# Softmax reciprocals regrouped through DRAM and VectorE instead of through TensorE and ScalarE

## What was changed

The two transposes on TensorE and ScalarE's copy of them are gone. VectorE writes the reciprocals once (128x8). SyncE stores them to DRAM in slot 1 behind the product, and loads them in slot 5 in four DMAs, one for each head, so that partition h*32+n holds, for each of four row blocks and two tiles, the reciprocal of row n of the block. In the next burst VectorE makes a block transpose with a broadcast input, which gives the layout of the heads, and multiplies. The v product's output has two buffers in bank 6 now. The last four products take the steps in earlier slots, the very last one all of them in its own burst. Two output pieces at the end have other slots.

```diff
-            pieces += pieces_of(b, OUT, run(at + 110, 3, 3) + run(at + 118, 3, 3) + run(at + 124, 2, 2) +
+            pieces += pieces_of(b, OUT, run(at + 110, 3, 3) + run(at + 118, 3, 3) + run(at + 126, 2) + run(at + 129, 1) +
                                 run(at + 131, 1, 1))
...
+PROMPT, LAST = PRODUCTS_ALL - NP // G, PRODUCTS_ALL - 1
...
+def rec_stored_at(u):
+    return [n for n in product_at(1, u) if n < LAST] + [n for n in product_at(0, u) if n == LAST]
+
+
+def moved_at(u):
+    return ([n for n in product_at(5, u) if n < PROMPT] + [n for n in product_at(2, u) if PROMPT <= n < LAST] +
+            [n for n in product_at(0, u) if n == LAST])
+
+
+def normalised_at(u):
+
+    return ([n for n in product_at(PAIR, u) if n < PROMPT] + [n for n in product_at(4, u) if PROMPT <= n < LAST] +
+            [n for n in product_at(0, u) if n == LAST])
+
+
+def heads_split_at(u):
+
+    return ([n for n in product_at(PAIR + 2, u) if n < PROMPT] + [n for n in product_at(5, u) if PROMPT <= n < LAST] +
+            [n for n in product_at(1, u) if n == LAST])
...
+        rec_dram = nc.dram_tensor("rec_dram", [P, PAIR], F32, kind="Internal").ap()
...
+        rec_one = sb("rec_one", [P, PAIR])
+        rec_moved = sb("rec_moved", [P, PAIR])
...
-        heads_out, rec_out = ps[:, 6, 0:2 * P], ps[:, 6, 2 * P:4 * P]
+        heads_out = [ps[:, 6, 0:2 * P], ps[:, 6, 2 * P:4 * P]]
...
+        def rec_moves():
+
+            moved = rec_moved[:].rearrange("p (j t) -> p j t", j=ROWS4)
+            return [(moved[h * HD:(h + 1) * HD], rec_dram[:, 2 * h:2 * (h + 1)].rearrange("(j n) t -> n j t", n=HD)) for h in range(HPG)]
...
+            def store_rec(n):
+
+                sp.wait_ge(s_rec, n + 1)
+                if n:
+                    sp.wait_ge(s_moved, 16 * len(rec_moves()) * n)
+                sp.dma_start(rec_dram, rec_one[:]).then_inc(s_rst, 16)
+
+            def move_rec(n):
+
+                sp.wait_ge(s_rst, 16 * (n + 1))
+                if n:
+                    sp.wait_ge(s_rt, n)
+                for to, one in rec_moves():
+                    sp.dma_start(to, one).then_inc(s_moved, 16)
...
-                for n in product_at(6, u):
+                for n in product_at(PAIR + 6, u):
                     if n < DIRECT:
                         store_heads(n)
...
-                for n in product_at(2, u):
+                for n in heads_split_at(u):
                     heads_split(n)
...
             def times_v(n):
 
                 g = n // 4
-                if n:
-                    pe.wait_ge(s_norm, n)
+                if n >= 2:
+                    pe.wait_ge(s_norm, n - 1)
...
-            def turn_rec(n):
-                pe.wait_ge(s_rec, n + 1)
-                for j in range(2):
-                    mm = pe.transpose(rec_out[:, j * P:(j + 1) * P],
-                                      rec_rep[:, j * HPG:(j + 1) * HPG].rearrange("p h d -> p (h d)"), ident[:])
-                mm.then_inc(s_rt, 1)
...
-            def copy_rec(n):
-                act.wait_ge(s_rt, n + 1)
-                if n:
-                    act.wait_ge(s_olo, n)
-                act.copy(o_norm[:], rec_out).then_inc(s_rc, 1)
...
-                dve.tensor_tensor(rec_rep[:], nonzero[:].unsqueeze(2).to_broadcast([P, PAIR, HD]),
-                                  rec_sum[:].unsqueeze(2).to_broadcast([P, PAIR, HD]), ALU.mult).then_inc(s_rec, 1)
+                dve.tensor_tensor(rec_one[:].rearrange("p (h t) -> p t h", h=HPG), nonzero[:].rearrange("p (t h) -> p t h", h=HPG),
+                                  rec_sum[:].rearrange("p (t h) -> p t h", h=HPG), ALU.mult).then_inc(s_rec, 1)
+
+            def turn_rec(n):
+
+                dve.wait_ge(s_moved, 16 * len(rec_moves()) * (n + 1))
+                if n:
+                    dve.wait_ge(s_norm, n)
+                dve.transpose(rec_rep[:], rec_moved[:].unsqueeze(2).to_broadcast([P, PAIR, HD])).then_inc(s_rt, 1)
...
                 dve.wait_ge(s_pv, n + 1)
-                dve.wait_ge(s_rc, n + 1)
-                dve.tensor_tensor(o_norm[:], heads_out, o_norm[:], ALU.mult).then_inc(s_norm, 1)
+                dve.wait_ge(s_rt, n + 1)
+                if n:
+                    dve.wait_ge(s_olo, n)
+                dve.tensor_tensor(o_norm[:].rearrange("p (t j n) -> p t j n", t=2, j=ROWS4),
+                                  heads_out[n % 2].rearrange("p (t j n) -> p t j n", t=2, j=ROWS4),
+                                  rec_rep[:].rearrange("p (j t) n -> p t j n", t=2), ALU.mult).then_inc(s_norm, 1)
...
+                for n in normalised_at(u):
+                    if n < LAST:
+                        turn_rec(n)
                 for n in product_at(0, u):
                     if n % NP < NT // 2:
                         adj_sums(n // NP, n % NP)
                     reciprocals(n)
+                    if n == LAST:
+                        turn_rec(n)
...
-                for n in product_at(0, u):
+                for n in normalised_at(u):
                     normalise(n)
```

More of the change, by code:

```diff
@@ L271, in adj_attention_block @@
         s_rec, s_rstep = sem("rec_ready"), sem("rec_step")
-        s_rt, s_rc = sem("rec_turned"), sem("rec_copied")
+        s_rst = sem("rec_stored")
+        s_moved, s_rt = sem("rec_moved_to_heads"), sem("rec_turned")
         s_pv1, s_pv = sem("first_chunks_read"), sem("heads_ready")
@@ L509, in _ @@
                     load_adj(u // HPG + 2)
+                for n in rec_stored_at(u):
+                    store_rec(n)
+                for n in moved_at(u):
+                    move_rec(n)
                 if u == 2:
@@ L741, in times_v @@
                     for h in range(HPG):
-                        mm = pe.matmul(ps[h * HD:(h + 1) * HD, 6, 0:2 * P],
+                        mm = pe.matmul(heads_out[n % 2][h * HD:(h + 1) * HD, :],
                                        v_sb[:, g // 2 % VH, c, (g % 2) * P + h * HD:(g % 2) * P + (h + 1) * HD],
@@ L864, in _ @@
                 for n, part, parts, kind, g, i in parts_at(u):
-                    if kind == "z":
-                        piece(n, part, parts, kind, g, i)
-                for n in product_at(0, u):
[L868 to L871, removed]
+                    piece(n, part, parts, kind, g, i)
         @block.scalar
@@ L949, in _ @@
                     copy_turned(w)
-                for n in product_at(0, u):
-                    copy_rec(n)
         @block.vector
```

## The computation

```python
h = jnp.maximum(_layernorm(x, axis=-1), 0.0)
q, k, v = (split_heads(h @ W.T) for W in (Wq, Wk, Wv))     # B, H, N, hd
a = jnp.einsum('bhnd,bhmd->bhnm', q, k) * scale + (adj + adj)[:, None]
row_nonzero = jnp.any(a != 0, axis=-1, keepdims=True)
a = jnp.where(row_nonzero, a, -jnp.inf)
p = jax.nn.softmax(a, axis=-1)
p = jnp.where(jnp.isnan(p), 0.0, p)
o = jnp.einsum('bhnm,bhmd->bhnd', p, v)
x = x + o.transpose(0, 2, 1, 3).reshape(B, N, D) @ Wo.T
```

## Where the time went without the edit

| | before |
|---|---|
| device time, median of 3 | 2715.72 us (2715.61 to 2716.84) |
| profiled execution, its time and its span | 2716.93 us, 2714.8 us |
| TensorE (PE) busy, share | 2678.1 us, 99% |
| VectorE (DVE) busy | 2196.5 us, 81% |
| ScalarE (ACT) busy | 1991.5 us, 73% |
| GpSimd (POOL) busy | 734.0 us, 27% |
| chain that ended last | PE 95%, DMA 1%, DVE 1%, ACT 1% |
| PE idle before the transposes of the exponentials (L727) | 9.7 us in all, 4.5 us of it ended by ScalarE's copies |
| PE, two transposes of the reciprocals (L752) | 128 times, 56.1 us of busy records |
| PE, eight transposes of one unit (L727) in the timeline | 1.04 us |
| ACT, copy of the turned reciprocals (L916) | 128 times, mean 373 ns |
| DVE, block transpose of 128x256 from PSUM (L1026) | 32 times, median 440 ns |
| DMA packets | 269,980, mean rate 193 GB/s |
| granted TensorE clock | 0.999 |

### Profiler output for the unedited kernel

The page is one execution under the profiler, slowest core; times in us unless marked ns, Lnnn a source line. Parts: engine busy times, 40 slices in busy tenths (PEclk is TensorE's granted clock), DMA queues, the critical chain, the costliest instruction groups (busy, mean ns, idle before and its releaser), DMA issues.

```text
span 2714.8 us, 60459 instructions
## 1 busy us (share of the span) xinstructions
PE 2678.1 (99%) x23360; PEld 2160.1 (80%) x23360; DVE 2196.5 (81%) x4149; ACT 1991.5 (73%) x3545; POOL 734.0 (27%) x1062
## 2 busy tenths in 40 slices
PE   7999999999999999999999999999999999999998
PEld 6787788888878888888888788887887888878776
DVE  6888878878888888888788877887878888788886
ACT  5777777777777777777777777777777777777774
POOL 3413224222332223322232232323224132141100
PEclk9999999999999999999999999999999999999999
DMA  6966467695676865768657685677766677666662
GB/s 211 294 176 194 139 185 210 174 263 158 179 220 172 243 174 176 210 191 242 177 167 206 203 238 156 186 197 216 210 179 185 189 223 205 176 183 173 183 190 78
DMA packets 269980, 524.56 MB, mean 193 GB/s; under 512 B 21377, under 2 KB 109441, under 8 KB 267649
## 3 DMA queue, kind: packets, MB, share of 16 engines
q1 hardware_dynamic: 269696, 520.70, 67.6%
HBM read 399.51 MB, written 121.11 MB: 192 GB/s over the span
## 4 chain that ended last, share of the span: by engine, by line
PE 95%; DMA 1%; DVE 1%; ACT 1%; issue 1%; SPq 0%; POOL 0%; POOLq 0%; DVEq 0%
PE ps L727 32%; PE ps L717 17%; PE ps L742 17%; PE ps L780 13%; PE ps L791 7%; PE ps L816 7%; PE ps L752 2%; PE ps L804 1%; PE ps L799 1%; PE ps L840 1%; DMA q_stack<-q_split 0%; DMA o_in<-o_split 0%; DVE probT L973 0%; DVE prob L963 0%; ACT prob L880 0%
## 5 line engine op out<-in xcount | busy, mean ns | idle before, releaser
L963 DVE CUSTOM_DVE_ANT_0 prob<-ps,adj_sb 128x1024 f32<-128x1024 f32 x1024 | 1252.1, 1223 | 267.2 <-PE ps L717 256.4
L880 ACT ACTIVATE prob<-prob,neg_max 128x1024 f32<-128x1024 f32 x1024 | 1180.6, 1153 | 133.5 <-DVE neg_max L963 132.2
L727 PEld LDWEIGHTS ps<-ident,prob 128*128 128x128 f32 x8192 | 942.9, 140 | 173.8 <-issue 41.2
L727 PE MATMUL ps<-ident,prob 128*128 128x128 f32 x8192 | 1069.6, 273 | 9.7 <-ACT probT L889 4.5
L973 DVE COPY probT<-ps 128x512 f32<-128x512 f32 x1024 | 703.9, 687 | 197.5 <-PE ps L742 132.7
L889 ACT COPY probT<-ps 128x512 f32<-128x512 f32 x1024 | 598.1, 584 | 234.0 <-PE ps L727 132.6
L717 PE MATMUL ps<-k_stack,q_stack 128*128 128x512 f32 x2048 | 658.4, 402 | 2.8 <-DMA q_stack<-q_split 2.0
L742 PE MATMUL ps<-probT,v_sb 128*32 128x256 f32 x8192 | 468.6, 381 | 0.0
L780 PE MATMUL ps<-hT_hi,w_proj 128*128 128x512 f32 x1024 | 437.5, 433 | 0.0
L742 PEld LDWEIGHTS ps<-probT,v_sb 128*32 128x32 f32 x8192 | 253.1, 110 | 200.3 <-issue 46.4
L717 PEld LDWEIGHTS ps<-k_stack,q_stack 128*128 128x128 f32 x2048 | 356.3, 189 | 59.6 <-DVE neg_max L963 2.9
(11 more groups left out here) (86 smaller groups left out, 1738.2 us busy)
## 6 DMA issues: line engine op xcount, KB each, us to landing
adj_sb<-in_adj SPq DMA_DIRECT2D x256, 512.0 KB, 4.2
q_stack<-q_split SPq DMA_DIRECT2D x252, 256.0 KB, 6.2
k_stack<-k_split SPq DMA_DIRECT2D x124, 512.0 KB, 8.3
k_split<-kf SPq DMA_DIRECT2D x63, 512.0 KB, 5.4
q_split<-qf SPq DMA_DIRECT2D x63, 512.0 KB, 6.4
w_proj<-w_split SPq DMA_DIRECT2D x62, 512.0 KB, 5.6
o_split<-o_hl SPq DMA_DIRECT2D x120, 256.0 KB, 6.7
x_ln<-in_x SPq DMA_DIRECT2D x116, 256.0 KB, 6.1
```

What stands on the lines that cost most here:

```text
L727: mm = pe.transpose(ps[:, 4 + half, c * P:(c + 1) * P], prob[:, u % DEEP, (4 * half + c) * P:(4 * half + c + 1) * P], ident[:])
L880: act.activation(prob[:, u % DEEP, :], prob[:, u % DEEP, :], ACT.Exp, bias=neg_max[:, n % 2, u % PAIR:u % PAIR + 1], scale=-1.0, accum_out ...
L963: dve.tensor_tensor_reduce(prob[:, u % DEEP, :], ps[:, 2 * (u % 2):2 * (u % 2) + 2, :].rearrange("p h m -> p (h m)"), adj_sb[:, tile % 2, ...
```

## On the chip

About level: a run takes 0.18% less time than it did.

| | before | changed |
|---|---|---|
| device time, median of 20 | 2715.66 us (2713.53 to 2718.92) | 2710.45 us (2707.26 to 2717.8) |
| ratio, 95% interval | | 0.9982 [0.9975, 0.9989] |
| span of the profiled execution | 2714.8 us | 2705.4 us |
| PE busy / ACT busy / DVE busy | 2678.1 / 1991.5 / 2196.5 us | 2660.1 / 1943.9 / 2202.0 us |
| DMA packets | 269,980 | 362,144 |

The change is worth 5.2 us (0.18%), not the 27 us forecast. The profiled execution of the changed kernel took 2707.26 us, the shortest of the 20; so the waits that its trace shows are fewer than those of a typical run. The runs also scatter over 10.5 us, where those of before scatter over 5.4 us.

A forecast was written before the change was run, and what follows sets the result against it. TensorE was taken to bound the kernel: 2715.7 us, less 29 us for the transposes removed from the bursts, plus 1 us for copy waits and 1.5 us at the end, gave 2689 us, range 2680 to 2704 us.

The forecast's parts named there:

- What bounds the kernel: Whole span: TensorE bounds it, busy 99%, so time taken from its queue in a burst should come off the span.
- The saving in the bursts: Each of 128 bursts on TensorE loses two identity transposes, 0.20 to 0.26 us: 26 to 33 us, taken as 29 us.
- TensorE's waits for the copies of the turned exponentials: Behind the burst: the wait for copies was to take back perhaps 1 us.
- What VectorE and ScalarE get: Behind the product: VectorE's block transpose, 0.44 us, fits in its 1.58 us idle; ScalarE loses a copy of 0.37 us.
- The step that failed: Sum of the forecast: beside 1 us for copy waits, only the end was charged, 1.5 us; nothing for DMAs between bursts.
- The rival: DMA queue: 640 tiny packets a burst raise load from 68% to some 88%, q_stack loads late, about 2730 us; slower 0.07.
- The end: After the last reciprocals: store and loads 5 to 6 us, then 2 us; moved output piece fills most; charged 1.5 us.

## Review

### Why the prediction was wrong

A gain of 27 us was forecast, and 5.2 us came. Two terms of the sum explain it: what the change frees in the bursts is 7 to 8 us smaller than taken, and the DMAs that replace it, which stood in the sum with nothing but the end, cost 14.4 us. The second is the main cause.

- **What bounds the kernel: right.** TensorE was said to bound it. Without the regrouping DMAs the kernel took 2696.0 us as against 2715.7 us, and this gain is about the sum of the steps by which TensorE's bursts moved together (21.3 us from the first to the last), less 1.1 us at the end.
- **The saving in the bursts: mis-sized.** A burst (64 matmuls with v) lost two transposes on TensorE. Their price was put at 0.20 us, by the distance between starts, to 0.26 us, by a quarter of the 1.04 us of eight other transposes; for 128 bursts 29 us was taken. The timeline gives 4.56 us from the start of a burst to the next transposes before and 4.39 us after, 0.17 us; without the DMAs the median step from one burst to the next is 0.17 us too. The distance between starts was the better reading. Even 0.20 us left out that the matmul behind has to take over the change from the burst (0.34 us to the next start instead of 0.31 us). Some bursts have nothing between them and the next unit's transposes, and they gain nothing at all: TensorE waits there for VectorE's copy anyway. With the regrouping DMAs left out TensorE's waits for the copies of the turned exponentials (probT) still rose from 6.0 us to 10.5 us, where 1 us was charged. In the last graph four bursts in a row had steps of 0.04, -0.01, 0.01 and -0.03 us. The timeline of one of them, before and then after:

```profile
2600.55 0.44 PE L752 MATMUL ps<-ident,rec_rep 128*128 128x128 f32 x2
...
2600.82 1.33 PE L727 MATMUL ps<-ident,prob 128*128 128x128 f32 x8
```

```profile
2588.62 0.66 PE L778 MATMUL ps<-ident,prob 128*128 128x128 f32 x4
...
2589.57 0.66 PE L778 MATMUL ps<-ident,prob 128*128 128x128 f32 x4 [0.30 <-DVE probT L1003]
```

  Without the reciprocals' transposes the first four start earlier, and the second four wait for the copy. From the first to the last burst the kernel without the DMAs gained 21.3 us (2624.0 us to 2602.7 us).
- **What VectorE and ScalarE get: right.** VectorE's block transpose took 0.44 us, VectorE's busy time rose by only 5.5 us, and ScalarE's fell by 47.6 us. The rise of the waits for copies has the cause just named.
- **The step that failed: the DMAs were taken to cost nothing but the end.** This is the main cause of the outcome. With the store, the four loads and their waits the kernel took 2710.45 us, without them 2696.0 us, which lies in the forecast range: they give back 14.4 us of 19.7 us. The prediction named late q_stack loads (the queries of the next head group, 256 KB each) as the danger and set it aside for their slack and the small size of the pieces. But in the step from the first to the second head group of a graph these loads are issued three slots before they are needed, at the first such place in a stretch where the queue is full (a share of 1.01 to 1.09 in each 5 us, against 67.6% in the mean), and TensorE already waited 2.0 us for them once. In the changed kernel it waited four times, 6.1 us, in its fastest run. With the DMAs left out one wait of 0.9 us remained. Of the 10.8 us between these two traced runs the q_stack waits are 5.2 us, a lower clock behind one of them 1.6 us, more wait for the copies of probT 1.1 us (1.0 us of it behind one burst, where VectorE had stood idle 0.66 us for the four small loads), a wait for o_in (the heads' output, loaded for the output product) 0.8 us, and the end 1.2 us.
- **The rival: its mechanism was right, its size wrong.** Late q_stack loads were forecast as the way to 2730 us, at 0.11 us a packet, by which the queue's share would go from 68% to 88%. It went to 69.0%, and no sum led from the 88% to 2730 us. In the queue's mean share the packets are cheap; they cost where a load has little slack.
- **Of what the 14.4 us consist.** The DMAs with nothing waiting for data took 2704.4 us, 8.4 us more than none; 1.9 us of that lie ahead of the first burst, so the DMAs cost about 6.5 us (5.8 us between the bursts of its trace). Five DMAs of 32 bytes in their place took 2699.76 us, so the packets are part of it and the number of DMAs another; one load instead of four took 2702.24 us, and only 0.5 us of that gain lay between the bursts, so SyncE's issue time is at most a small part. SyncE's wait for the reciprocals alone cost 1.4 us, with overlapping intervals. The way through DRAM at the end costs 1.2 us (18.7 us from the last burst against 17.5 us without DMAs). That leaves about 5 us that only DMAs and waits together bring; a store moved one slot later, which made SyncE wait 57.9 us for its landing, cost another 6.9 us, which suggests that the two add up on each other. Some of the 14.4 us, and so perhaps of these 5 us, goes with the clock: the mean granted clock was 0.999 in all five runs without the DMAs, and in the changed kernel 0.999 in six runs, 0.998 in seven and 0.997 in seven, whose median was 2713.0 us against 2708.7 us of the other thirteen. An estimate from these: the changed kernel's mean lies 0.001 lower, and 0.001 of 2710 us is 2.7 us at full clock, so 2 to 3 us of the 14.4 us. How much of the 5 us is the wait for the landing, in runs slower than the profiled one, stays open.
- **The end: half right.** The last reciprocals' way through DRAM and two moved output pieces were charged with 1.5 us. The store and loads were put at 5 to 6 us, and VectorE got the loads 5.0 us after it wrote the reciprocals. In all the traces show a loss of about 2.5 us: the lead over the kernel before was 11.9 us at the burst near 2626 us and 9.4 us at the end. Without the DMAs the lead fell by 1.4 us in the same stretch, with the same moved pieces; the rest, 1.1 to 1.2 us, is the way through DRAM.

In the Trainium skill, "DMA: Bandwidth & Descriptors", section "Rules for kernel authors", transfers under 64 KB are mostly overhead and should be coalesced. The runs agree in part: five DMAs of 32 bytes for each product cost 3.8 us by the medians, but one load of 4 KB in place of four of 1 KB gained only 2.2 us, of which 1.6 us lay ahead of the first burst.

### What to carry to other kernels

When work is moved from the engine that bounds a kernel to DMAs, their price need not show in bytes or issue time. Here most of what could be counted was how much later the tightest load behind them in the same program landed (5.2 of 10.8 us); find that load and its slack in the stretch where the queue is full, not in the mean share. Compare a wait with the kernel before at the same place: one of the changed kernel's four waits for q_stack had been there all along. Price an instruction that is taken out by start distances in its own place, with its successor's, and look for the bursts in which its engine waits anyway. And a kernel with the suspected DMAs left out and all other work kept tells in one run how much they cost.

### What the runs showed of the hardware

- A wait of TensorE for q_stack was sometimes followed by a lower clock, and sometimes not. Windows of the changed kernel and then of the one before (stretch, its length, busy us of PE, PEld, DVE, ACT and POOL, then the granted clock, the DMA share, GB/s):

```profile
130.00:134.00 4.00, 1.94 (x13) 1.54 (x12) 1.51 (x2) 2.19 (x6) 1.99 (x4) 0.95 0.94 310
134.00:138.00 4.00, 4.00 (x17) 3.33 (x17) 2.56 (x6) 2.19 (x5) 1.82 (x4) 0.63 0.91 248
```

```profile
130.00:134.00 4.00, 2.35 (x15) 2.08 (x16) 1.62 (x3) 2.04 (x4) 1.61 (x5) 1.00 0.97 337
134.00:138.00 4.00, 4.00 (x27) 3.52 (x26) 3.62 (x7) 3.21 (x6) 0.83 (x1) 1.00 1.02 206
```

  The waits were alike, 2.06 and 1.99 us. A mean clock of 0.63 says that part of the 4 us was granted 1.2 GHz and the rest 2.4 GHz. The same instructions behind the wait took 4.96 us instead of 3.35 us, so the fall cost 1.6 us of the 2.75 us that the changed kernel lost there; the wait itself was no new loss. Three more waits for q_stack, the first two with the store issued one slot later, the third with one load in place of four and nothing waiting for data:

```profile
133.94 1.19 PE L771 MATMUL ps<-k_stack,q_stack 128*128 128x512 f32 x2 [4.64 <-DMA q_stack<-q_split]
2106.32 1.02 PE L771 MATMUL ps<-k_stack,q_stack 128*128 128x512 f32 x2 [2.03 <-DMA q_stack<-q_split]
132.06 0.70 PE L773 MATMUL ps<-k_stack,q_stack 128*128 128x512 f32 x2 [2.65 <-DMA q_stack<-q_split]
```

  Behind the first two the clock fell (a mean of 0.62 from 134 to 138 us and of 0.76 from 2108 to 2112 us), behind the third it stayed at 1.00, as behind the changed kernel's wait of 2.29 us. So the length of the wait alone didn't decide it.
- The times of the changed kernel scatter over 10.5 us, with the store one slot later over 21.5 us, and without the regrouping DMAs over 1.6 us.
- The mean share of the DMA queue hardly measured packets here: with 5 small packets a burst it was 69.9%, with 640 it was 69.0% (the changed kernel) and 70.7% (the same DMAs with nothing waiting for data), and with none 67.9%.
